# LoRA products of neighbouring up units in the two row halves of TensorE's array

## The chip, the cores and the metric

The kernel runs on the 8 cores of one Trainium2 chip. Each core works on its own 410 tokens, no core waits for another, and the time is that of the slowest core, in microseconds (us). Three runs of the kernel before gave 484.5, 485.85 and 487.47 us; their median is 485.85 us.

## The reference, cut to what matters

Two layers, each a block-sparse projection and a feed-forward part, run over 3,280 tokens of width 1024. The change touches only the last part, a feed-forward layer whose weights are 4-bit codes with one scale for 64 of them, with a LoRA term of rank 16 beside each product:

```python
B, S, D, H, R = (2, 512, 1024, 2752, 16)
w_up = dequant_nf4(w_up_codes, w_up_absmax, (H, D)).T
y1 = x1 @ w_up + b_up + x1 @ w_up_lora_a @ w_up_lora_b
x2 = jax.nn.relu(y1)
w_down = dequant_nf4(w_down_codes, w_down_absmax, (D, H)).T
y2 = x2 @ w_down + b_down + x2 @ w_down_lora_a @ w_down_lora_b
```

## The kernel before, in words

Everything in this part lies transposed: features on the 128 partitions, the core's 410 tokens along the free axis. The hidden width 2752 is cut into 22 **up units** of 128 features (HJ = 22); the odd one, of only 64 features (LAST = 64), is unit 0. The output width 1024 is cut into 8 **down groups** of 128 features, and each takes the hidden chunks in three parts of 8, 8 and 6.

For every up unit TensorE multiplies the unit's unpacked f32 weights with the tokens `xt` in 8 steps k (`up_product`, L1301 to L1315). Each step is an f32 matmul of 128x128 weights on 410 columns, which the trace shows as two instructions, so there are 16 for a unit (L1309). Then `up_rank` (L1317 to L1323) adds the LoRA term in one f16 matmul over 64 rows: its weights `lb` are the LoRA's B, its moving side is `z` = A x, and both lie in partitions 64 to 127 alone. (They hold 64 rows rather than 16 because high and low parts of a number stand in groups of 16 rows of their own.) The sum ends with this matmul, which counts up `used`. Sums go by turns into two PSUM banks, `acc[0]` for even units and `acc[1]` for odd ones.

Unit 0 is special. Its product fills only the lower 64 columns of the array and `la` (the LoRA's A) fills the upper 64, in pairs of matmuls (L1313, L1314); the upper half is z. ScalarE copies it out as f16 (`lora_z`, L1237), VectorE computes its low part (`low_z`, L1290), and only then can the first LoRA matmul run. So TensorE's order is product 0, product 1, LoRA 0, LoRA 1, and from unit 2 on product u, LoRA u. Product u first waits until the ReLU of unit u-2 has emptied the bank.

The LoRA weights come by DMA as f32 (`b_in`, 64 rows of 2816 columns) and are turned into f16 parts in two pieces of 512 and 2304 columns: ScalarE writes the high part (`lora_high`, L1232), VectorE the low one (`lora_low`, L1284).

Beside this runs the unpacking of the 4-bit codes: four bends on ScalarE (L310) and four limits on VectorE (L324) by turns, and a multiplication with the scales on GpSimd (L345). An unpacked unit lies in one of 14 slots until TensorE has used it. The order on each engine is written out by step (`run_steps`, `stages`). In step s ScalarE issues bend 0 of one unit, in step 2 `lora_z`, then bend 3 of an older unit, then the ReLUs (`hidden`, L1255) that `hidden_step` gives to this step, then the other bends. The ReLUs of units 0, 1 and 2 are all in step 3, that of a later unit u in step max(u-2, 1+u+u//5). Each engine keeps strictly to its written order, so a ReLU whose sum isn't finished holds all bends behind it.

After the up units come the down groups (`down`, L1340). Group 0 is interleaved with the second LoRA (`quarters`, L1331; `fold_quarters`, L1338; copies at L1242 and L1247 on ScalarE). Group n from 2 on waits for `output` of group n-2 (L1262), which stands in ScalarE's written order too.

Of the kernel before, what the change touches and what calls it, by code (L numbers as in the profile page):

```python
# [13 lines left out]
F16 = mybir.dt.float16  # L14
BF16 = mybir.dt.bfloat16
I32 = mybir.dt.int32
ALU = mybir.AluOpType
ACT = mybir.ActivationFunctionType
AX = mybir.AxisListType

P = 128
# [5 lines left out]
TOK = TOK_ROWS + TXT_ROWS  # L27
# [4 lines left out]
KC = D // P  # L32
# [6 lines left out]
HJ = -(-HID // P)  # L39
RANK = 16  # L40
# [75 lines left out]
WU = 1.0 / NQ["unit"]  # L116
# [4 lines left out]
LAST = HID - (HJ - 1) * P  # L121
# [1011 lines left out]
def nf4_forward(nc, io, ident32, hs, xt, unpack, lora, out, o_stored):  # L1133
# [7 lines left out]
    SL = 32.0  # L1141
    with ExitStack() as ctx:
        nm = "nf_"
        sb = lambda n, s, d=F32: ctx.enter_context(nc.sbuf_tensor(nm + n, s, d))
# [12 lines left out]
        zs, fold = sb("zs", [P, TOK]), sb("fold", [P, LAST])  # L1157
        lora["b2"] = b2
        la, b_in, bu, bd, a_loaded, b_loaded, b2_loaded, consts = (lora[n] for n in "la b_in bu bd a_loaded b_loaded b2_loaded consts".split())
        lb, z = (sb(n, [P, cols], F16)[LAST:P] for n, cols in (("lb", HJ * P), ("z", TOK)))  # L1160
        acc = [pb(f"acc{i}", [P, HALF]) for i in range(2)]
        (a2_loaded, fold_loaded, b_high, b_ready, bias_ready, z_done, z_high, z_ready, relu_ready, quarters_done, quarters_taken,
         z2_done, z2_ready, o_ready) = (sem(n) for n in (
            "a2_loaded fold_loaded b_high b_ready bias_ready z_done z_high z_ready relu_ready quarters_done quarters_taken "
            "z2_done z2_ready o_ready").split())
        used = unpack["used"]
        FIRST_B = 4 * P
        B_PARTS = [(b_in[:, cols], lb[:, cols]) for cols in (slice(0, FIRST_B), slice(FIRST_B, HJ * P))]
        blk = ctx.enter_context(nc.Block())

        def here(do, lag):
# [3 lines left out]
        def stages(do):  # L1175

            return [here(do[i], LAGS[i]) for i in (0, 3, 2, 1)]
# [11 lines left out]
        def chunk_of(u):  # L1189

            return u - 1 if u else HJ - 1
# [32 lines left out]
        @blk.scalar  # L1224
        def _(act):
            A = nc.scalar.activation

            def lora_high(n, q, i):

                src, dst = B_PARTS[n]  # L1230
                act.wait_ge(b_loaded, 16)
                A(dst, src, ACT.Copy, scale=SL).then_inc(b_high, 1)  # L1232

            def lora_z(t, q, i):

                act.wait_ge(z_done, 1)
                A(z, acc[0][LAST:P, 0:TOK], ACT.Copy, scale=WU / SL).then_inc(z_high, 1)  # L1237

            def take_quarters(t, q, i):

                act.wait_ge(quarters_done, 1)
                A(zs[:], acc[1][:, 0:TOK], ACT.Copy, scale=WU).then_inc(quarters_taken, 1)  # L1242

            def lora_z2(t, q, i):

                act.wait_ge(z2_done, 1)
                A(x2[LAST:P, HJ - 1], acc[1][LAST:P, 0:TOK], ACT.Copy).then_inc(z2_ready, 1)  # L1247

            def hidden(u, q, i):

                rows, j = slice(0, P if u else LAST), chunk_of(u)
                if u == 0:
                    act.wait_ge(bias_ready, 1)
                act.wait_ge(used, u + 1)
                A(x2[rows, j], acc[q][rows, 0:TOK], ACT.Relu, scale=1.0 / WU ** 2, bias=bu_scaled[rows, j:j + 1]).then_inc(relu_ready, 1)  # L1255

            def output(n, q, i):

                act.wait_ge(used, UP_UNITS + PARTS * (n + 1))
                if n >= 2:  # L1260
                    act.wait_ge(o_stored[q], 16 * i)
                A(o[q][:], acc[q][:, 0:TOK], ACT.Identity, bias=bd[:, n:n + 1]).then_inc(o_ready, 1)  # L1262

            lora_high(0, 0, 0)
            bends = stages(unpack["bend"])
            run_steps([bends[0], (-2, 1, lora_z), bends[1], by_step(hidden_step, HJ, hidden), *bends[2:], (-3, 1, lambda n, q, i: lora_high(1, q, i)),
                       (-last_step - 2, 1, take_quarters), (-last_step - 3, 1, lora_z2), by_step(out_step, KC, output)])

# [4 lines left out]
        @blk.vector  # L1273
        def _(dve):
            v = nc.vector
            dve.wait_ge(consts, 16 * 2)
            v.tensor_scalar(bu_scaled[:], bu[:], 1.0 / WU, None, ALU.mult).then_inc(bias_ready, 1)

            def lora_low(n, q, i):

                low = slice(96 - LAST, 96 - LAST + RANK)
                src, dst = B_PARTS[n]
                dve.wait_ge(b_high, n + 1)
                v.scalar_tensor_tensor(out=dst[low], in0=src[low], scalar=SL, in1=dst[low], op0=ALU.mult, op1=ALU.subtract).then_inc(b_ready, 1)  # L1284

            def low_z(t, q, i):

                low = slice(0, RANK)
                dve.wait_ge(z_high, 1)
                v.scalar_tensor_tensor(out=z[low], in0=acc[0][LAST:LAST + RANK, 0:TOK], scalar=WU / SL, in1=z[low],  # L1290
                                       op0=ALU.mult, op1=ALU.subtract).then_inc(z_ready, 1)

            lora_low(0, 0, 0)
            limits = stages(unpack["limit"])
            run_steps([limits[0], (-2, 1, low_z), *limits[1:], (-3, 1, lambda n, q, i: lora_low(1, q, i))])

        @blk.tensor
        def _(pe):
            mm = nc.tensor.matmul

            def up_product(u):  # L1301

                y = acc[u % 2][:, 0:TOK]
                w = unpack["weights"](u)
                if u >= 2:
                    pe.wait_ge(relu_ready, u - 1)
                if u:
                    for k in range(KC):
                        mm(y, w[:, k * P:(k + 1) * P], xt[:, k], start=(k == 0), stop=False)  # L1309
                    return  # L1310
                pe.wait_ge(a_loaded, 16)
                for k in range(KC):
                    mm(y[0:LAST], w[:, k * P:k * P + LAST], xt[:, k], start=(k == 0), stop=False)  # L1313
                    last = mm(y[LAST:P], la[:, k], xt[:, k], start=(k == 0), stop=(k == KC - 1))  # L1314
                last.then_inc(z_done, 1)  # L1315

            def up_rank(u):  # L1317

                if u == 0:
                    pe.wait_ge(z_ready, 1)  # L1320
                pe.wait_ge(b_ready, 1 if u * P < FIRST_B else 2)
                n = P if u else LAST
                mm(acc[u % 2][0:n, 0:TOK], lb[:, u * P:u * P + n], z, start=False, stop=True).then_inc(used, 1)  # L1323

            def quarters():

# [36 lines left out]
                            c = COUNT[t]  # L1363
                            mm(y[:, FIRST[t]:FIRST[t] + c], hs[0:c, t, n * P:(n + 1) * P], ident32[0:c, 0:c], is_transpose=True, start=False, stop=False)  # L1364

            up_product(0)
            up_product(1)
            up_rank(0)
            up_rank(1)
            for u in range(2, HJ):  # L1370
                up_product(u)
                up_rank(u)
            for n in range(KC):
                down(n)

# [1 line left out]
def build(nc, io, out):  # L1377

    with ExitStack() as ctx:
        keep = lambda n, s, d=F32: ctx.enter_context(nc.sbuf_tensor(n, s, d))  # L1380
# [7 lines left out]
        xt = w_gu.rearrange("p a k n -> p (a k n)").bitcast(F32)[:, 0:KC * TOK].rearrange("p (k t) -> p k t", k=KC)  # L1388
        lora = {n: ctx.enter_context(nc.semaphore("lora_" + n)) for n in "a_loaded b_loaded b2_loaded consts".split()}
        unpack = unpacker(nc, ctx, io, offs, [w_attn0[:, k] for k in range(KC)], lora)  # L1390
        take = carve(unpack["spare_space"])
        lora.update(la=take([KC, P - LAST]), b_in=take([HJ * P])[LAST:P], bu=keep("bu", [P, HJ]), bd=keep("bd", [P, KC]))

        def load_lora():

# [88 lines left out]
```

## Time and profile before

| what | value |
|---|---|
| median of three runs | 485.85 us |
| the profiled execution | 485.56 us, of which 483.8 us are the span of its slowest core, core 3 |
| spans of the eight cores | 477.6 to 483.8 us |
| TensorE busy (matmul) | 416.0 us, 86% of the span |
| VectorE, ScalarE, GpSimd busy | 333.1, 300.4 and 190.5 us |

The span is the time from the first to the last instruction of a core. The profile shows one execution. A busy TensorE is not one at its peak: matmuls overlap and their ends are modelled, so distances between starts say more than durations.

### The profile page before, as it was taken

The page shows a single profiled execution, that of the slowest core. Times are in us where ns is not written, and L with a number is a line of the kernel's source. Part 1 is how long each engine was busy: PE and PEld are TensorE (multiplying, and loading weights), DVE is VectorE, ACT ScalarE, POOL GpSimd, SP SyncE. Part 2 cuts the span into 40 slices and gives each one's busy share as a digit, 9 for nine tenths or more (in the row PEclk, how much of TensorE's full clock was granted, in tenths as well). Part 3 has the DMA queues.
Part 4 walks back from the last instruction along what each step waited for, and adds up shares of the span by engine and source line. Part 5 has one row for each costly group of instructions (what it writes and reads, how often), then busy time and mean ns, then how long its engine had stood idle before and what let it go on. Part 6 is the DMA issues. An engine that isn't in the chain of part 4 may idle for free.

```text
span 483.8 us, 4884 instructions; the slowest of 8 cores (477.6 to 483.8 us)
## 1 busy us (share of the span) xinstructions
PE 416.0 (86%) x1686; PEld 217.7 (45%) x1686; DVE 333.1 (69%) x454; ACT 300.4 (62%) x366; POOL 190.5 (39%) x128
## 2 busy tenths in 40 slices
PE   0225988997689999378999999999999899999996
PEld 0213653443344454234555555555545455555553
DVE  2899826548889966565699898897988994910000
ACT  0799129655547446374899898988979994810000
POOL 3110004599677470503055354453553552520000
PEclk9999998999999999678999999999999999999999
DMA  5999999985000042578168999877785975000000
GB/s 143 311 281 249 169 231 322 306 218 176 4 0 0 1 112 64 146 177 232 53 177 221 219 212 206 215 214 203 196 236 171 232 198 129 17 18 1 17 17 17
DMA packets 25673, 73.95 MB, mean 153 GB/s; under 512 B 4192, under 2 KB 7648, under 8 KB 25584
## 3 DMA queue, kind: packets, MB, share of 16 engines
q1 hardware_dynamic: 23040, 70.50, 54.2%
q0 software_dynamic: 2608, 3.15, 4.7%
q8 instruction: 13, 0.21, 0.2%
q14 instruction: 12, 0.10, 0.1%
HBM read 75.10 MB, written 1.68 MB: 159 GB/s over the span
## 4 chain that ended last, share of the span: by engine, by line
PE 48%; DVE 4%; ACT 3%; issue 1%
PE nf_acc L1309 24%; PE nf_acc L1355 21%; DVE nf_work L324 3%; ACT nf_work L310 3%; PE nf_acc L1323 1%; PE nf_acc L1331 1%; PE nf_acc L1364 1%; DVE w_attn L324 1%; ACT nf_o L1262 0%; PE nf_acc L1338 0%; ACT nf_lb L1232 0%; ACT nf_x L1255 0%; ACT nf_z L1237 0%; ACT nf_x L1247 0%
## 5 line engine op out<-in xcount | busy, mean ns | idle before, releaser
L324 DVE SCALAR_TENSOR_TENSOR nf_work<-nf_codes,nf_work 128x1024 f32<-128x1024 int32 (+1 forms) x114 | 126.6, 1167 | 18.0 <-ACT nf_work L310 17.8
L310 ACT ACTIVATE nf_work<-nf_work,offs 128x1024 f32<-128x1024 f32 (+1 forms) x126 | 128.6, 1059 | 3.0 <-DVE nf_work L324 2.2
L1309 PE MATMUL nf_acc<-w_gu,w_attn 128*128 128x410 f32 x240 | 88.4, 521 | 1.7 <-ACT nf_x L1255 1.7
L345 POOL TENSOR_TENSOR w_attn<-w_attn,un_pool 128x1024 f32<-128x1024 f32 x18 | 42.4, 2355 | 68.8 <-DVE w_attn L324 67.2
L1355 PE MATMUL nf_acc<-nf_x,w_attn 128*128 128x410 f32 x176 | 61.7, 508 | 1.2 <-ACT nf_o L1262 1.2
L1309 PEld LDWEIGHTS nf_acc<-w_gu,w_attn 128*128 128x128 f32 x240 | 45.0, 192 | 38.5 <-issue 36.6
L1355 PE MATMUL nf_acc<-nf_x,un_pool 128*128 128x410 f32 x176 | 62.0, 508 | 0.0
L1096 PE MATMUL ly_pO<-w_attn,ly_xnt 128*128 128x512 f32 x128 | 58.1, 609 | 3.4 <-ACT hs L610 2.6
L1355 PEld LDWEIGHTS nf_acc<-nf_x,w_attn 128*128 128x128 f32 x176 | 33.0, 190 | 27.7 <-issue 25.8
L1355 PEld LDWEIGHTS nf_acc<-nf_x,un_pool 128*128 128x128 f32 x176 | 32.9, 190 | 26.3 <-issue 25.6
L1262 ACT ACTIVATE nf_o<-nf_acc,bd 128x410 f32<-128x410 f32 x8 | 4.8, 602 | 61.9 <-PE nf_acc L1355 54.8
L310 ACT ACTIVATE nf_work<-nf_codes,offs 128x1024 f32<-128x1024 int32 (+1 forms) x38 | 41.5, 1093 | 0.7 <-DVE w_attn L324 0.4
L979 POOL TENSOR_TENSOR ly_mv<-ly_mv,ly_mhalf 128x1 f32<-128x1 f32 x16 | 10.8, 674 | 74.7 <-DVE ly_mv L797 74.6
L1096 PEld LDWEIGHTS ly_pO<-w_attn,ly_xnt 128*128 128x128 f32 x128 | 24.4, 195 | 32.9 <-issue 28.6
L1309 PE MATMUL nf_acc<-w_gu,un_pool 128*128 128x410 f32 x96 | 34.7, 513 | 0.0
L398 PE MATMUL ly_pT<-ly_qgT,ones_blocks 128*128 128x32 f32 (+1 forms) x18 | 4.7, 370 | 34.0 <-ACT ly_qgT L392 29.1
L1092 PE MATMUL ly_pO<-w_attn,ly_xnt 128*128 128x512 f32 x64 | 30.8, 636 | 0.0
L791 DVE BATCH_NORM_STATS2 ly_st<-hs 128x6 f32<-128x512 f32 x32 | 20.5, 681 | 14.1 <-ACT hs L610 8.5
L324 DVE SCALAR_TENSOR_TENSOR w_attn<-nf_codes,nf_work 128x1024 f32<-128x1024 int32 (+1 forms) x20 | 23.2, 1159 | 9.5 <-ACT nf_work L310 9.5
L324 DVE SCALAR_TENSOR_TENSOR un_pool<-un_pool 128x1024 f32<-128x1024 int32 x12 | 22.9, 1931 | 8.3 <-ACT un_pool L310 8.0
L310 ACT ACTIVATE un_pool<-un_pool,offs 128x1024 f32<-128x1024 f32 (+1 forms) x16 | 18.2, 1145 | 15.7 <-DVE un_pool L324 10.0
L345 POOL TENSOR_TENSOR un_pool<-un_pool 128x1024 f32<-128x1024 f32 x7 | 16.5, 2358 | 25.1 <-DVE un_pool L324 25.1
(186 smaller groups left out, 580.7 us busy)
## 6 DMA issues: line engine op xcount, KB each, us to landing
nf_codes<-in_codes SPq DMA_DIRECT2D x30, 512.0 KB, 5.8
un_pool<-in_absmax SPq DMA_DIRECT2D x50, 256.0 KB, 4.7
w_attn<-in_am SPq DMA_DIRECT2D x16, 512.0 KB, 12.1
w_attn<-in_aw SPq DMA_DIRECT2D x16, 512.0 KB, 10.5
nf_absmax<-in_absmax SPq DMA_DIRECT2D x26, 256.0 KB, 5.4
nf_codes<-in_codes SPq DMA_DIRECT2D x8, 384.0 KB, 4.2
un_pool<-in_codes SPq DMA_DIRECT2D x4, 512.0 KB, 9.6
w_attn<-in_codes SPq DMA_DIRECT2D x4, 512.0 KB, 7.3
```

The costliest lines, as they stand in the source:

```text
L310: nc.scalar.activation(work[:, 0:n], (codes if i == 0 else work)[:, 0:n], ACT.Prelu, scale=scale, bias=offs[:, i:i + 1], alpha=leak).then_ ...
L324: nc.vector.scalar_tensor_tensor(out=(slots[u % len(slots)] if last else work)[:, 0:n], in0=codes[:, 0:n], scalar=offset, in1=work[:, 0:n] ...
L345: nc.gpsimd.tensor_tensor(top, top, absmax[:, 0:n], ALU.mult).then_inc(unpacked, 1)
L791: last = v.bn_stats(st[:, 6 * half:6 * half + 6], hs[:, t, HALF * half:HALF * (half + 1)])
L979: G.tensor_tensor(mv[n][t][:, 3:4], mv[n][t][:, 2:3], mhalf[:], ALU.pow).then_inc(root_ready[n], 1)
L1092: last = mm(o[:, half], x[:, k], w[:, k, HALF * half:HALF * (half + 1)], start=(k == 0), stop=(k == KC - 1))
L1096: last = mm(o[:, half], x[:, k], w[:, k, HALF * half:HALF * (half + 1)], start=(k == 0), stop=(k == KC - 1))
L1309: mm(y, w[:, k * P:(k + 1) * P], xt[:, k], start=(k == 0), stop=False)
L1323: mm(acc[u % 2][0:n, 0:TOK], lb[:, u * P:u * P + n], z, start=False, stop=True).then_inc(used, 1)
L1331: last = mm(acc[1][g:g + 2 * RANK, 0:TOK], la2[rows, j], x2[rows, j], start=(j < 4), stop=(j >= HJ - 4))
L1355: last = mm(y, w[:, k * P:(k + 1) * P], x2[:, j], start=(j == 0), stop=(j == HJ - 1))
L1364: mm(y[:, FIRST[t]:FIRST[t] + c], hs[0:c, t, n * P:(n + 1) * P], ident32[0:c, 0:c], is_transpose=True, start=False, stop=False)
```

## The change

The LoRA rows of the odd units move into partitions 0 to 63, those of the even units stay in 64 to 127; `lb` and its input become 128 rows of 1408 columns (rearranged on the host by `up_lora`). `z` gets a second copy in partitions 0 to 63, made by VectorE after `low_z`. A new function `up_ranks(u)` issues the LoRA matmuls of units u and u+1 one behind the other, into the two banks, after the product of the even unit u. The sum of an odd unit so begins with the LoRA matmul and ends with the product, and counts `used` there. For units 0 and 1 the pair stands inside the product of unit 1, ahead of its last two steps k. ScalarE's and VectorE's pieces of the LoRA weights have half the columns; VectorE computes the low part in two instructions for each piece, one for each half of the rows.

```diff
-        lb, z = (sb(n, [P, cols], F16)[LAST:P] for n, cols in (("lb", HJ * P), ("z", TOK)))
+        lb, z = sb("lb", [P, HJ // 2 * P], F16), sb("z", [P, TOK], F16)
...
-        FIRST_B = 4 * P
-        B_PARTS = [(b_in[:, cols], lb[:, cols]) for cols in (slice(0, FIRST_B), slice(FIRST_B, HJ * P))]
+        FIRST_B = 2 * P
+        B_PARTS = [(b_in[:, cols], lb[:, cols]) for cols in (slice(0, FIRST_B), slice(FIRST_B, HJ // 2 * P))]
...
-                A(z, acc[0][LAST:P, 0:TOK], ACT.Copy, scale=WU / SL).then_inc(z_high, 1)
+                A(z[LAST:P], acc[0][LAST:P, 0:TOK], ACT.Copy, scale=WU / SL).then_inc(z_high, 1)
...
-                low = slice(96 - LAST, 96 - LAST + RANK)
                 src, dst = B_PARTS[n]
                 dve.wait_ge(b_high, n + 1)
-                v.scalar_tensor_tensor(out=dst[low], in0=src[low], scalar=SL, in1=dst[low], op0=ALU.mult, op1=ALU.subtract).then_inc(b_ready, 1)
+                for low in (slice(2 * RANK, 3 * RANK), slice(LAST + 2 * RANK, LAST + 3 * RANK)):
+                    last = v.scalar_tensor_tensor(out=dst[low], in0=src[low], scalar=SL, in1=dst[low], op0=ALU.mult, op1=ALU.subtract)
+                last.then_inc(b_ready, 1)
...
-                low = slice(0, RANK)
+                low = slice(LAST, LAST + RANK)
                 dve.wait_ge(z_high, 1)
-                v.scalar_tensor_tensor(out=z[low], in0=acc[0][LAST:LAST + RANK, 0:TOK], scalar=WU / SL, in1=z[low],
+                v.scalar_tensor_tensor(out=z[low], in0=acc[0][low, 0:TOK], scalar=WU / SL, in1=z[low],
                                        op0=ALU.mult, op1=ALU.subtract).then_inc(z_ready, 1)
+                dve.wait_ge(z_ready, 1)
+                v.tensor_copy(z[0:LAST], z[LAST:P]).then_inc(z_ready, 1)
...
+            rows_of = lambda u: slice(0, LAST) if u % 2 else slice(LAST, P)
+
             def up_product(u):
 
                 y = acc[u % 2][:, 0:TOK]
                 w = unpack["weights"](u)
-                if u >= 2:
+                if u == 0:
+                    pe.wait_ge(a_loaded, 16)
+                    for k in range(KC):
+                        mm(y[0:LAST], w[:, k * P:k * P + LAST], xt[:, k], start=(k == 0), stop=False)
+                        last = mm(y[LAST:P], la[:, k], xt[:, k], start=(k == 0), stop=(k == KC - 1))
+                    last.then_inc(z_done, 1)
+                    return
+                if u >= 2 and u % 2 == 0:
                     pe.wait_ge(relu_ready, u - 1)
+                odd = u % 2 == 1
+                for k in range(KC):
+                    if u == 1 and k == KC - 2:
+                        up_ranks(0)
+                    last = mm(y, w[:, k * P:(k + 1) * P], xt[:, k], start=(k == 0 and (not odd or u == 1)), stop=(k == KC - 1 and odd))
+                if odd:
+                    last.then_inc(used, 1)
+
+            def up_ranks(u):
+
+                pe.wait_ge(z_ready, 2)
+                pe.wait_ge(b_ready, 1 if u // 2 * P < FIRST_B else 2)
                 if u:
-                    for k in range(KC):
-                        mm(y, w[:, k * P:(k + 1) * P], xt[:, k], start=(k == 0), stop=False)
-                    return
-                pe.wait_ge(a_loaded, 16)
-                for k in range(KC):
-                    mm(y[0:LAST], w[:, k * P:k * P + LAST], xt[:, k], start=(k == 0), stop=False)
-                    last = mm(y[LAST:P], la[:, k], xt[:, k], start=(k == 0), stop=(k == KC - 1))
-                last.then_inc(z_done, 1)
-
-            def up_rank(u):
-
-                if u == 0:
-                    pe.wait_ge(z_ready, 1)
-                pe.wait_ge(b_ready, 1 if u * P < FIRST_B else 2)
-                n = P if u else LAST
-                mm(acc[u % 2][0:n, 0:TOK], lb[:, u * P:u * P + n], z, start=False, stop=True).then_inc(used, 1)
+                    pe.wait_ge(relu_ready, u)
+                for v in (u, u + 1):
+                    n = P if v else LAST
+                    last = mm(acc[v % 2][0:n, 0:TOK], lb[rows_of(v), u // 2 * P:u // 2 * P + n], z[rows_of(v)], start=(v > u > 0), stop=(v == u))
+                    if v == u:
+                        last.then_inc(used, 1)
...
-            up_product(0)
-            up_product(1)
-            up_rank(0)
-            up_rank(1)
-            for u in range(2, HJ):
+            for u in range(0, HJ, 2):
                 up_product(u)
-                up_rank(u)
+                if u:
+                    up_ranks(u)
+                up_product(u + 1)
...
-        lora.update(la=take([KC, P - LAST]), b_in=take([HJ * P])[LAST:P], bu=keep("bu", [P, HJ]), bd=keep("bd", [P, KC]))
+        lora.update(la=take([KC, P - LAST]), b_in=take([HJ // 2 * P]), bu=keep("bu", [P, HJ]), bd=keep("bd", [P, KC]))
...
+    def up_lora(w):
+
+        w = w.reshape(P - LAST, HJ // 2, 2, P)
+        return c(np.concatenate([w[:, :, 1], w[:, :, 0]], 0)).reshape(P, HJ // 2 * P)
```

## Rows read from the trace of the kernel before

**Rows 1.** Spans and granted clock of two cores.

```profile
core 3: 483.8 us, clock 0.979
...
core 5: 483.1 us, clock 0.982
```

**Rows 2.** Page, part 4: shares of the chain by line.

```profile
PE nf_acc L1309 24%; PE nf_acc L1355 21%; DVE nf_work L324 3%; ACT nf_work L310 3%; PE nf_acc L1323 1%; PE nf_acc L1331 1%; PE nf_acc L1364 1%; DVE w_attn L324 1%; ACT nf_o L1262 0%; PE nf_acc L1338 0%; ACT nf_lb L1232 0%; ACT nf_x L1255 0%; ACT nf_z L1237 0%; ACT nf_x L1247 0%
```

**Rows 3.** Chain that ended last, by time: start us, us, what.

```profile
236.70 0.28 PE nf_acc L1323
236.98 5.71 PE nf_acc L1309 x16
...
344.46 0.28 PE nf_acc L1323
...
361.82 0.85 PE nf_acc L1338 x2
...
383.37 0.61 ACT nf_o L1262
...
384.03 5.78 PE nf_acc L1355 x16
...
390.46 15.17 PE nf_acc L1355 x44
```

**Rows 4.** Timeline, first units: start us, us, engine, line ... [idle before <-releaser].

```profile
214.43 0.51 PE L1313 MATMUL nf_acc<-w_gu,w_attn 128*64 128x410 f32 x1
...
214.45 0.51 PE L1314 MATMUL nf_acc<-w_gu,un_pool 128*64 128x410 f32 x1
...
215.23 5.78 PE L1309 MATMUL nf_acc<-w_gu,w_attn 128*128 128x410 f32 x16
...
220.94 0.10 PEld L1323 LDWEIGHTS nf_acc<-nf_z,nf_lb 64*64 64x64 f16 x1 [0.59 <-issue]
...
221.23 0.09 PEld L1323 LDWEIGHTS nf_acc<-nf_z,nf_lb 64*128 64x128 f16 x1 [0.19 <-issue]
...
223.27 7.45 PE L1309 MATMUL nf_acc<-w_gu,w_attn 128*128 128x410 f32 x16 [1.69 <-ACT nf_x L1255]
```

**Rows 5.** Timeline, TensorE's weight loads around the LoRA matmul of unit 15.

```profile
307.69 0.19 PEld L1309 LDWEIGHTS nf_acc<-w_gu,w_attn 128*128 128x128 f32 x1 [0.15 <-issue]
...
308.47 0.09 PEld L1323 LDWEIGHTS nf_acc<-nf_z,nf_lb 64*128 64x128 f16 x1 [0.59 <-issue]
...
308.75 0.30 PEld L1309 LDWEIGHTS nf_acc<-w_gu,w_attn 128*128 128x128 f32 x2 [0.18 <-issue]
```

**Rows 6.** Timeline, VectorE ahead of the first ReLU.

```profile
208.12 0.18 DVE L1277 TENSOR_SCALAR nf_bu_scaled<-bu 128x22 f32<-128x22 f32 x1 [7.33 <-PEq L62]
...
209.91 1.23 DVE L324 SCALAR_TENSOR_TENSOR nf_work<-w_attn,nf_work 128x1024 f32<-128x1024 int32 x1 [0.45 <-ACT nf_work L310]
...
218.20 0.58 DVE L1290 SCALAR_TENSOR_TENSOR nf_z<-nf_acc,nf_z 16x410 f16<-16x410 f32 x1
```

**Rows 7.** Waits: who waited for whom, us in total, times, longest.

```profile
ACT nf_x L1255 <- PE nf_acc L1323: 16.8, 9, 7.4
```

**Rows 8.** Timeline, ScalarE: a ReLU, and the second LoRA's last copy.

```profile
222.53 1.09 ACT L1255 ACTIVATE nf_x<-nf_acc,nf_bu_scaled 64x410 f32<-64x410 f32 x2
...
252.10 0.59 ACT L1255 ACTIVATE nf_x<-nf_acc,nf_bu_scaled 128x410 f32<-128x410 f32 x1
...
332.81 0.60 ACT L1255 ACTIVATE nf_x<-nf_acc,nf_bu_scaled 128x410 f32<-128x410 f32 x1 [1.57 <-PE nf_acc L1323]
...
362.69 0.51 ACT L1247 ACTIVATE nf_x<-nf_acc 64x410 f32<-64x410 f32 x1 [3.04 <-PE nf_acc L1338]
```

**Rows 9.** Line 1232 (high part of LoRA weights): durations min/median/max.

```profile
L1232 ACT ACTIVATE nf_lb<-un_pool x2: 627/1374/2121, 208.1 to 233.6; 64x512 f16<-64x512 f32 x1, 64x2304 f16<-64x2304 f32 x1
```

**Rows 10.** Timeline, GpSimd finishing unit 6.

```profile
240.94 2.35 POOL L345 TENSOR_TENSOR w_attn<-w_attn,un_pool 128x1024 f32<-128x1024 f32 x1 [13.97 <-DVE w_attn L324]
```

**Rows 11.** Windows: us, TensorE busy (instructions), granted clock, DMA share, GB/s.

```profile
223.30:230.70 7.40, 7.40 (x17) 0.77 0.84 221
```

More of the change, by code:

```diff
@@ L1461 @@
                                     down_units(A["L1_ffn_w_down_absmax"].reshape(D, HID // NFB).T, P // NFB)])),
-        "ula": chunks(thrice(A["L1_ffn_w_up_lora_a"].T).T), "ulb": c(np.roll(pad_rows(thrice(A["L1_ffn_w_up_lora_b"]).T, HJ * P), P, axis=0).T),
+        "ula": chunks(thrice(A["L1_ffn_w_up_lora_a"].T).T), "ulb": up_lora(np.roll(pad_rows(thrice(A["L1_ffn_w_up_lora_b"]).T, HJ * P), P, axis=0).T),
         "dla": chunks(pad_rows(pad_rows(A["L1_ffn_w_down_lora_a"].T, 2 * RANK).T, HJ * P)), "dlb": c(A["L1_ffn_w_down_lora_b"]),
```

## The prediction

> **What bounds the kernel now.** I read the list of cores first: core 3 sets the time with 483.8 us, core 5 is 0.7 behind it [rows 1]. The page's chain by line comes next: 24% and 21% of the span are products of the up units and of the down groups, every other line has 3% or less [rows 2]. The chain in order of time then shows where: from unit 2 on it doesn't leave TensorE until the middle of the down groups. It is a regular pattern of 16 instructions of product and one of LoRA, 18 periods from the LoRA of unit 3 (236.70) to that of unit 21 (344.46), thus 107.76 / 18 = 5.987 us each [rows 3]. So in this stage every us taken from TensorE's own stream counts, unless another engine comes to set the pace.
>
> There are two places where TensorE waits: 1.69 us ahead of unit 2, for the ReLU of unit 0 [rows 4], and shortly before 384.03, where down group 2 waits for the output of group 0, which ScalarE starts at 383.37 [rows 3].
>
> **What a LoRA matmul costs.** In the down groups 44 product instructions take 15.17 us, 0.345 each [rows 3]. Sixteen of them take 5.516, so of the period of 5.987 the LoRA takes 0.471 us. The weight loads show what is in it: the last load of the product is at 307.69, 0.78 ahead of the LoRA's load at 308.47, which is not pulled forward as the product's loads are; after it the next product's load at 308.75 comes 0.28 later [rows 5]. Streaming is the smaller part of the 0.47; the rest is getting out of one shape of matmul and back into the other. Two LoRA matmuls in a row share this: those of units 0 and 1 are only 0.29 apart now, although they use the same rows [rows 4].
>
> **The pairs of units 2 to 21.** The change leaves the number of matmuls as it is, but makes 20 of these detours 10. Saved: 10 x 0.471, less what the second matmul of each pair costs. No row shows two matmuls in the two row halves. Bounds for the second one:
> - 0.02 us, if both run beside each other as the column halves of unit 0 do, 214.43 and 214.45 [rows 4];
> - 0.29 us, if they follow each other as LoRA 0 and 1 do now [rows 4]. A weight load that waits for the other's would cost 0.09 [rows 5], in between.
>
> I take 0.02, since the column halves are the nearest row: two different parts of the array, weights and moving data of different partitions, different sums. 10 x (0.471 - 0.02) = 4.5 us. With 0.29 it is 1.8.
>
> The Trainium skill bears on this: "TensorE: Matmul & The Clock Gate", Part 3 (packing small matmuls), says that matmuls in different row groups run at the same time and adds some 4 ns for each further one. By it the sum would be 10 x 0.467 = 4.7 us rather than 4.5; the trace has it for column halves only, at 20 ns.
>
> **Units 0 and 1.** The pair inside product 1 saves TensorE about the 0.27 between 0.29 and 0.02, but product 2 starts when the ReLU of unit 0 is done, and TensorE already stands for 1.69 us there [rows 4]. That ReLU at 222.53 [rows 8] directly follows bends; it does not wait for TensorE, so counting `used` earlier doesn't bring it forward. The saving becomes idle time: 0. What can move this start is the chain of ScalarE and VectorE ahead of it:
> - The first high part has 256 instead of 512 columns. From 627 ns for 512 and 2121 for 2304 [rows 9], 0.83 ns a column, this is 0.21 us less at the head of ScalarE's chain. VectorE's low part becomes two instructions, some 0.2 longer; it falls into an idle time of 0.45 before 209.91 [rows 6].
> - The new copy of z (64 x 410, f16) stands on VectorE behind `low_z`, with a wait for `low_z` itself. Queued behind it are the limits, for which ScalarE's bends wait, and so the ReLU. Bounds: 0.18 us (a 128 x 22 instruction) and 0.58 (`low_z` with its 410 columns) [rows 6]. I take 0.4 with the handover.
>
> Together -0.21 to +0.4, I take 0. Does the pair find z ready? `low_z` ends at 218.78, the copy by 219.0 to 219.4. TensorE comes to it after 12 of the 16 instructions of product 1, 215.23 + 0.1 + 12 x 0.345 = 219.47. Just ready; if it's late by some tenths, the 1.69 idle takes that too.
>
> **Who could come to set the pace.** With 11.52 us for two units (2 x 5.516 + 0.49), the pair of unit u stands at 230.72 + 11.52 (u - 2) / 2.
> - Waits moved: the pair of u needs the ReLU of u - 1. The closest is that of unit 5, which ScalarE runs at 252.10 because VectorE paces it there [rows 8]; the pair of 6 comes at 253.76, 1.1 us after its end. The other ReLUs have more.
> - Weights: unit 6 is finished by GpSimd at 243.29 [rows 10], product 6 would start at 248.1. After that unpacking gains on TensorE.
> - ScalarE: in nine places it waits for TensorE with a ReLU, 16.8 us, and without the 7.4 of unit 2 still 9.4 [rows 7]. TensorE gives back 4.5 of these. So ScalarE stays ahead and its work moves forward with TensorE; at unit 19 it waits 1.57 [rows 8].
> - The second piece of LoRA weights has half the columns too: ScalarE saves some 0.96 by the slope above, VectorE needs about 0.15 more. The pair of 4 needs it at 242.2 and it is done by 238. It saves nothing on TensorE.
> - The wait at 384.03: the output of group 0 stands behind 20.7 us of bends and limits that begin with the copy at 362.69, for which ScalarE waits 3.04 us for TensorE [rows 8]. TensorE reaches this 4.5 earlier. ScalarE, which follows the ReLU of unit 19, reaches it some 3.9 earlier (product 19 starts at 323.2; the period of 5.987 puts it at 326.8 now, and its `used` no longer waits 0.3 for a LoRA). Its slack falls to about 2.4; the copy, the output and everything behind move by the full 4.5.
>
> From 384.03 to the end TensorE runs without a stop and nothing is changed.
>
> **Sum.** 4.5 + 0 + 0 = 4.5 us off a profiled execution of 485.56 (span 483.8 and 1.8 around it): 481.1. It lies 0.3 below the median of 485.85; 4.5 off that is 481.3, which I forecast. Own range 480.2 to 482.3.
>
> **Rivals.**
> - *The halves don't run beside each other* (14%). For it: the present pair at 0.29, and no row of row halves. Against: unit 0's column halves. Second matmul 0.09 to 0.29: saved 3.8 to 1.8, time 482.0 to 484.0, at 0.29 it is 484.0.
> - *ScalarE keeps its time* (7%). If bends and limits, not ReLUs, pace ScalarE after unit 19, the copy comes at 362.69 - 3.04, and only 3.0 us pass through to the output of group 0. 482.8. Against: 9.4 us of waits for TensorE.
> - *Changing between row halves costs a detour of its own* (6%), the slower side. If TensorE empties itself between the two matmuls of a pair and once more before the full array, the second costs as much as a whole detour. It decides at 0.471 us for the second matmul: above it the kernel is slower, by 1 us for each 0.1. With 0.471 and the 0.34 that one more instruction takes to run through, 0.81, it is 10 x 0.34 = 3.4 slower, 489.2. For it: LoRA loads are never pulled forward [rows 5]. Against: 0.29 between the present two, where even the widths differ (64 and 128 columns).
> - *Nothing comes of it* (4%): another core or an engine's phase swallows it, 485 to 486. A single effect could add or hide 1.7 us: core 3 needed 7.45 us for the product after its idle time where 5.78 is normal [rows 4], with a granted clock of 0.77 of full speed over it [rows 11], part of it at 1.2 GHz, the lower of the two levels, right after the idle 1.69. Without it core 5 would lead, 0.7 lower; the idle time stays, so I count on neither.
>
> **Numbers.** Forecast 69%. Half a percent, about what a measurement of this kernel can tell from no change, is 2.4 us: 483.4. Faster: the forecast nearly whole, ScalarE's case, two thirds of the first rival: 0.82. Same: the rest of that, the last case: 0.12. Slower: 0.06. Range 480.0 to 484.0; it takes in both bounds of the second matmul, and leaves out the slower rival and half of "nothing".
>
> **What would show it.** Weight loads of the two LoRA matmuls about 0.02 apart in ten places, and from the pair of unit 2 to that of unit 20 103.7 us (9 x 11.52) where it is 107.8 now. Down group 0 4.5 us nearer to the start of product 2. ReLU of unit 0 at an unchanged distance from the start of the stage, TensorE idle 1.7 to 2.1 ahead of unit 2. The copy for the second LoRA still waiting over 2 us for TensorE, group 2 waiting as before. I am wrong if the two loads are 0.1 us or more apart, if TensorE waits for a ReLU or for z inside the up units, or if the wait of group 2 grows.

## The result and the profile after

The changed kernel took 481.08 us as the median of five runs, the kernel before 485.85. Two of the five, at 522 and 525, ran with a lowered clock on one die; the other three are 478.63, 479.70 and 481.08, and every ratio and interval in this document leaves such executions out, while the medians are over all. The ratio is 0.9889, with an interval of 0.9852 to 0.9926, so about 5.4 us (3.6 to 7.2) were gained. In a second measurement it was 478.59 against 485.31, ratio 0.9886 (0.9828 to 0.9944). Forecast were 481.3 and a range of 480.0 to 484.0. That 481.08 lies so near 481.3 is partly luck: the median of the three is 479.70, 0.3 below the range, and the forecast gain of 4.5 us stands against the 5.4 of the ratio.

The page of the changed kernel, TensorE's busy row and the chain by line:

```profile
PE 412.0 (86%) x1686; PEld 216.9 (45%) x1686; DVE 329.8 (69%) x457; ACT 298.7 (62%) x366; POOL 189.8 (40%) x128
...
PE nf_acc L1323 23%; PE nf_acc L1369 21%; DVE nf_work L324 3%; ACT nf_work L310 2%; PE nf_acc L1345 1%; PE nf_acc L1378 1%; DVE w_attn L324 1%; PE nf_acc L1335 1%; ACT nf_o L1262 0%; PE nf_acc L1352 0%; ACT nf_x L1255 0%; ACT nf_z L1237 0%; ACT nf_lb L1232 0%; ACT nf_x L1247 0%
```

The product of the up units has become line L1323, that of the down groups L1369, the LoRA matmuls L1335. The chain has the same shape as before [rows 2].

The chain that ended last, in order of time, core 4 (start us, us, what):

```profile
224.99 5.75 PE nf_acc L1323 x16
230.74 0.28 PE nf_acc L1335 x2
231.02 11.22 PE nf_acc L1323 x32
242.24 0.28 PE nf_acc L1335 x2
...
334.27 0.28 PE nf_acc L1335 x2
334.55 5.71 PE nf_acc L1323 x16
340.26 5.52 PE nf_acc L1369 x16
...
357.13 0.85 PE nf_acc L1352 x2
...
378.69 0.61 ACT nf_o L1262
...
379.35 5.78 PE nf_acc L1369 x16
...
385.78 15.17 PE nf_acc L1369 x44
```

The LoRA matmuls now come in twos, 0.28 in the chain for both as before for one [rows 3]. From the pair of unit 2 to that of unit 20 it is 334.27 - 230.74 = 103.53 us, 11.503 for two units. Less 32 product instructions of 0.3448 (15.17 us for 44 of them) this leaves 0.47: **the whole price of one detour, and nothing for the second matmul**. At the other end, group 2 waits as before, 1.24 us ahead of the product at 379.35.

The profiled executions need care: their spans differ by 4.5 us (483.8 and 479.3), and that this is the forecast sum is chance. The slowest core is another one, its stage begins 2 us later (product 0 at 210.24 instead of 208.27), and the spell at lower clock is missing. So I compare stretches: from the first matmul of product 0 to the first of down group 0, on every core, from the timelines of TensorE.

Before, this is 134.70 to 134.72 us on six cores, 134.89 on core 7 and 136.40 on core 3, whose product 2 took 7.45 us [rows 4]. After, it is 129.85 to 129.86 on five cores and 129.92, 129.96 and 130.27 on the others: 4.84 us less. From the start of down group 0 to the end of the span it is 138.9 to 139.3 before and 138.5 to 139.8 after. The gain all lies between, as forecast.

The first units on core 4 after the change (start us, us, engine, line, operation):

```profile
219.82 0.58 DVE L1291 SCALAR_TENSOR_TENSOR nf_z<-nf_acc,nf_z 16x410 f16<-16x410 f32 x1
...
220.44 0.27 DVE L1294 COPY nf_z<-nf_z 64x410 f16<-64x410 f16 x1
...
222.15 0.10 PEld L1335 LDWEIGHTS nf_acc<-nf_z,nf_lb 64*64 64x64 f16 x1 [0.59 <-issue]
...
222.44 0.09 PEld L1335 LDWEIGHTS nf_acc<-nf_z,nf_lb 64*128 64x128 f16 x1 [0.18 <-issue]
...
224.24 1.09 ACT L1255 ACTIVATE nf_x<-nf_acc,nf_bu_scaled 64x410 f32<-64x410 f32 x2
...
224.99 5.75 PE L1323 MATMUL nf_acc<-w_gu,w_attn 128*128 128x410 f32 x16 [0.62 <-ACT nf_x L1255]
...
230.66 0.10 PEld L1335 LDWEIGHTS nf_acc<-nf_z,nf_lb 64*128 64x128 f16 x2 [0.59 <-issue]
```

### The profile page after: what moved, and what is told of

It is laid out like the page before. It is cut to its first block, busy times and chain, and to the rows that moved or that the text cites. A ratio compares the mean times of both kernels' runs of the same rounds, so it can differ in the third digit from the quotient of the medians.

```text
span 479.3 us, 4887 instructions; the slowest of 8 cores (471.5 to 479.3 us)
## 1 busy us (share of the span) xinstructions
PE 412.0 (86%) x1686; PEld 216.9 (45%) x1686; DVE 329.8 (69%) x457; ACT 298.7 (62%) x366; POOL 189.8 (40%) x128
## 3 DMA queue, kind: packets, MB, share of 16 engines
HBM read 75.10 MB, written 1.68 MB: 160 GB/s over the span
## 4 chain that ended last, share of the span: by engine, by line
PE 48%; DVE 4%; ACT 3%; issue 1%
PE nf_acc L1323 23%; PE nf_acc L1369 21%; DVE nf_work L324 3%; ACT nf_work L310 2%; PE nf_acc L1345 1%; PE nf_acc L1378 1%; DVE w_attn L324 1%; PE nf_acc L1335 1%; ACT nf_o L1262 0%; PE nf_acc L1352 0%; ACT nf_x L1255 0%; ACT nf_z L1237 0%; ACT nf_lb L1232 0%; ACT nf_x L1247 0%
## 5 line engine op out<-in xcount | busy, mean ns | idle before, releaser
L310 ACT ACTIVATE nf_work<-nf_work,offs 128x1024 f32<-128x1024 f32 (+1 forms) x126 | 128.8, 1062 | 3.5 <-DVE nf_work L324 2.9
L1323 PE MATMUL nf_acc<-w_gu,w_attn 128*128 128x410 f32 x240 | 85.5, 511 | 0.6 <-ACT nf_x L1255 0.6
L345 POOL TENSOR_TENSOR w_attn<-w_attn,un_pool 128x1024 f32<-128x1024 f32 x18 | 43.5, 2419 | 64.3 <-DVE w_attn L324 59.6
L1369 PE MATMUL nf_acc<-nf_x,w_attn 128*128 128x410 f32 x176 | 61.8, 508 | 1.2 <-ACT nf_o L1262 1.2
L1369 PE MATMUL nf_acc<-nf_x,un_pool 128*128 128x410 f32 x176 | 61.9, 508 | 0.0
L1323 PEld LDWEIGHTS nf_acc<-w_gu,w_attn 128*128 128x128 f32 x240 | 44.6, 189 | 37.5 <-issue 36.1
L1096 PE MATMUL ly_pO<-w_attn,ly_xnt 128*128 128x512 f32 x128 | 56.5, 595 | 2.3 <-ACT hs L610 2.0
L1369 PEld LDWEIGHTS nf_acc<-nf_x,w_attn 128*128 128x128 f32 x176 | 33.0, 190 | 27.7 <-issue 25.8
L1369 PEld LDWEIGHTS nf_acc<-nf_x,un_pool 128*128 128x128 f32 x176 | 33.0, 190 | 26.4 <-issue 26.4
L1323 PE MATMUL nf_acc<-w_gu,un_pool 128*128 128x410 f32 x96 | 34.0, 510 | 0.0
L1092 PE MATMUL ly_pO<-w_attn,ly_xnt 128*128 128x512 f32 x64 | 30.4, 628 | 0.0
L324 DVE SCALAR_TENSOR_TENSOR un_pool<-un_pool 128x1024 f32<-128x1024 int32 x12 | 19.7, 1657 | 7.3 <-ACT un_pool L310 7.1
```

What stands on the lines that cost most here:

```text
L310: nc.scalar.activation(work[:, 0:n], (codes if i == 0 else work)[:, 0:n], ACT.Prelu, scale=scale, bias=offs[:, i:i + 1], alpha=leak).then_ ...
L324: nc.vector.scalar_tensor_tensor(out=(slots[u % len(slots)] if last else work)[:, 0:n], in0=codes[:, 0:n], scalar=offset, in1=work[:, 0:n] ...
L345: nc.gpsimd.tensor_tensor(top, top, absmax[:, 0:n], ALU.mult).then_inc(unpacked, 1)
L1092: last = mm(o[:, half], x[:, k], w[:, k, HALF * half:HALF * (half + 1)], start=(k == 0), stop=(k == KC - 1))
L1096: last = mm(o[:, half], x[:, k], w[:, k, HALF * half:HALF * (half + 1)], start=(k == 0), stop=(k == KC - 1))
L1323: last = mm(y, w[:, k * P:(k + 1) * P], xt[:, k], start=(k == 0 and (not odd or u == 1)), stop=(k == KC - 1 and odd))
```

## The experiments

The stretch from product 0 to down group 0 was read in each kernel for all eight cores. It is steady to a few hundredths on most cores and tells the kernels apart where the total scatters by 1 us and more.

| run | stretch on most cores | all cores | ratio to before (interval) |
|---|---|---|---|
| changed kernel again | 129.86 | 129.84 to 130.06 | 0.9886 (0.9828 to 0.9944) |
| both LoRA matmuls in one half, paired | 131.83 | 131.81 to 131.99 | 0.9948 (0.9924 to 0.9971) |
| two halves, unpaired | 134.45 | 134.44 to 134.74 | 1.0002 (0.9973 to 1.0031) |
| first pair behind product 1 | 129.87 | 129.85 to 130.25 | 0.9897 (0.9856 to 0.9938) |
| first pair in one shape | 129.86 | 129.85 to 129.87 | 0.9889 (0.9844 to 0.9933) |
| 128 rows, unpaired | 128.82 | 128.80 to 129.23 | 0.9872 (0.9820 to 0.9924) |
| 128 rows, paired | 128.81 | 128.80 to 128.83 | 0.9872 (0.9840 to 0.9904) |
| 128 rows, paired, ReLU 0 earlier | 127.80 (three cores) | 127.80 to 128.55 | 0.9856 (0.9836 to 0.9876) |
| no LoRA matmuls | 125.37 | 125.29 to 128.74 | 0.9857 (0.9783 to 0.9931) |

**Pairs, but in one half.**

```diff
-            up_product(0)
-            up_product(1)
-            up_rank(0)
-            up_rank(1)
-            for u in range(2, HJ):
+            for u in range(0, HJ, 2):
                 up_product(u)
-                up_rank(u)
+                if u:
+                    up_ranks(u)
+                up_product(u + 1)
...
+                for v in (u, u + 1):
+                    n = P if v else LAST
+                    last = mm(acc[v % 2][0:n, 0:TOK], lb[:, v * P:v * P + n], z, start=(v > u > 0), stop=(v == u))
```

> The kernel before with the order of the changed one: the LoRA matmuls of units u and u+1 stand one behind the other, the first pair inside product 1, but both use partitions 64 to 127 as before. The stretch from the start of product 2 to the start of down group 0 took 121.5 us before (119.8 without the spell at lower clock) and 115.3 after. Theory (two causes: one detour for two, and the halves run beside each other): the second matmul of a pair costs 0.17 to 0.29 us here instead of 0.01, the stretch is 116.9 to 118.1, the time 482.7 to 484. Rival (the order alone brings it, the row halves nothing): the stretch is 115.3, the time about 481.

It took 481.59 us against 484.62. TensorE's weight loads around a pair in this kernel:

```profile
298.96 0.19 PEld L1312 LDWEIGHTS nf_acc<-w_gu,w_attn 128*128 128x128 f32 x1 [0.15 <-issue]
...
299.74 0.11 PEld L1330 LDWEIGHTS nf_acc<-nf_z,nf_lb 64*128 64x128 f16 x2 [0.59 <-issue]
...
300.19 0.30 PEld L1312 LDWEIGHTS nf_acc<-w_gu,w_attn 128*128 128x128 f32 x2 [0.34 <-issue]
```

Both LoRA loads stand in one row, at 299.74 for 0.11 us, but the product's load comes 0.45 later, where it is 0.28 in the changed kernel (230.66 and 230.94) and before [rows 5]. So the second matmul costs 0.17, the lower end of what was expected. Its weights are loaded at once, so this isn't the load; it is as much as a LoRA matmul takes in the run with full rows below, where nothing but its own streaming seems to be left. The stretch is 2.0 us longer than in the changed kernel; 0.25 of these have another cause, as the next run shows. The pairing alone gives 10 x (0.47 - 0.17) = 3.0 (measured 2.9), the two halves the other 1.7. Both causes of the theory hold, and the pairing is the larger one.

**Two halves, not paired.** `up_product` and `up_rank` as before, with the changed layout of `lb` and `z`:

```diff
+                mm(acc[u % 2][0:n, 0:TOK], lb[rows_of(u), u // 2 * P:u // 2 * P + n], z[rows_of(u)], start=False, stop=True).then_inc(used, 1)
```

> The changed kernel's row halves, copy of z and half-sized pieces of LoRA weights, but each LoRA matmul behind its own product, as before. Theory: 22 detours again, the stretch from product 2 to down group 0 is 119.8 us (20 x 5.99), the time 485 to 486. Rival (the half-sized pieces or the halves alone bring it): the stretch is under 118, the time under 483.5.

484.39 against 484.62: nothing. The halves alone bring nothing in the matmuls. The stretch is 134.45 and not 134.70, and the 0.25 us lie ahead of product 2. ScalarE starts the first high part of the LoRA weights and then the first bend:

```profile
208.10 0.63 ACT L1232 ACTIVATE nf_lb<-un_pool 64x512 f16<-64x512 f32 x1 [1.48 <-PEq L62]
208.75 1.12 ACT L310 ACTIVATE nf_work<-w_attn,offs 128x1024 f32<-128x1024 int32 x1
```

```profile
210.07 0.42 ACT L1232 ACTIVATE nf_lb<-un_pool 128x256 f16<-128x256 f32 x1 [4.39 <-PEq L62]
210.40 1.10 ACT L310 ACTIVATE nf_work<-w_attn,offs 128x1024 f32<-128x1024 int32 x1
```

Before (core 3) the bend starts 0.65 behind the high part, after the change (core 4) 0.33. From this bend to the ReLU of unit 0 it was 13.78 and is 13.84, at 224.24. The same 0.33 and some 0.07 stand in this run; the kernels that keep the old pieces and have no copy of z (both in one half, full rows) have 0.65 and 13.78 on every core where TensorE isn't late. So the smaller piece brings 0.32, and the copy of z together with the split low part takes 0.07 back. In the changed kernel the same 0.25 is in the 4.84; the pairs make the other 4.59.

**The first pair behind product 1.**

```diff
-                    if u == 1 and k == KC - 2:
-                        up_ranks(0)
...
                 up_product(u + 1)
+                if u == 0:
+                    up_ranks(0)
```

> The changed kernel itself, for comparison on the same chip as the three others. From the start of product 0 to that of down group 0 its cores took 129.85 to 130.27 us, before 134.7 (136.4 with the spell at lower clock); the same is expected, and a time 4.5 to 5.5 us below the kernel before.

> The changed kernel with the pair of units 0 and 1 behind product 1, all else as changed. Theory (its place matters only where TensorE comes late to product 1): on cores with 8.0 us or less from product 0 to product 1 the stretch from product 0 to down group 0 stays 129.9 us; on those with over 8.2 it is 0.2 to 0.4 longer than in the changed kernel. Median within 0.5 us of the changed kernel. Rival (the place brings part of the gain on all cores, since the ReLU of unit 0 may start earlier): 130.3 or more on all cores.

The changed kernel came out as in its first run, in the ratio (0.9886 and 0.9889) and in the stretches. The edited one took 479.55, the changed one beside it 478.59, with intervals that overlap widely. The theory's stretches came: 129.85 to 129.89 on six cores, and 130.05 and 130.25 on the two with 8.03 and 8.23 us between product 0 and product 1. In the changed kernel a core with 8.26 has 129.92. So the place inside product 1 is worth 0.2 to 0.3 us where TensorE comes late, nothing elsewhere.

**The first pair in one shape.**

```diff
+                    if v == 1:
+                        for cols in (slice(0, LAST), slice(LAST, P)):
+                            mm(acc[1][cols, 0:TOK], lb[rows_of(1), cols], z[rows_of(1)], start=False, stop=False)
+                        continue
```

> The changed kernel, but the LoRA matmul of unit 1 is two of 64 columns each, so that all of the first pair's have 64 rows by 64 columns. In the changed kernel the first pair's loads are 0.29 us apart, all later pairs' 0.01. Theory (a change of the matmul's shape, 64x64 to 64x128, makes TensorE empty itself between the two): the three loads are within 0.05 us, and from the first of them to the next product's load it is 0.28 us instead of 0.57. Rival (the first pair is slow for another reason, as the position inside an f32 product or the wait): 0.29 between loads remains. Total time as the changed kernel, since the saving goes into TensorE's wait for the ReLU of unit 0.

```profile
219.30 0.10 PEld L1339 LDWEIGHTS nf_acc<-nf_z,nf_lb 64*64 64x64 f16 x1 [0.59 <-issue]
219.31 0.11 PEld L1337 LDWEIGHTS nf_acc<-nf_z,nf_lb 64*64 64x64 f16 x2
219.60 0.30 PEld L1323 LDWEIGHTS nf_acc<-w_gu,w_attn 128*128 128x128 f32 x2 [0.18 <-issue]
```

Three loads within 0.01 us, and the product's 0.30 later; with 64x64 and 64x128 columns it was 0.29 between the first two (222.15 and 222.44 above). The change of shape is what costs. The stretch didn't move, as the saving goes into the wait ahead of product 2.

**LoRA over all 128 rows.**

```diff
+            nc.gpsimd.memset(z_all[0:LAST], 0.0).then_inc(zeros, 1)
+            nc.gpsimd.memset(lb_all[0:LAST], 0.0).then_inc(zeros, 1)
...
-                mm(acc[u % 2][0:n, 0:TOK], lb[:, u * P:u * P + n], z, start=False, stop=True).then_inc(used, 1)
+                mm(acc[u % 2][0:n, 0:TOK], lb_all[:, u * P:u * P + n], z_all[:], start=False, stop=True).then_inc(used, 1)
```

> The kernel before, its order unchanged, but each LoRA matmul runs over all 128 partitions; the lower 64 rows of its weights and of z are zeros that GpSimd writes once. Theory (the 0.47 us is for the change between 128 and 64 rows): the LoRA's weights are loaded ahead as a product's are, it costs 0.17 to 0.20 us, the stretch is 110.3 + 20 x 0.19 = 114.1 us, the time about 480. Rival (it is the change between f32 and f16, whatever the rows): the load is not pulled forward, 0.47 us stay, the stretch is 119.8, the time 485 to 486.

478.07 against 484.62. Its weight loads around the LoRA matmul, and its chain:

```profile
296.64 0.19 PEld L1312 LDWEIGHTS nf_acc<-w_gu,w_attn 128*128 128x128 f32 x1 [0.15 <-issue]
296.99 0.10 PEld L1327 LDWEIGHTS nf_acc<-nf_z,nf_lb 128*128 128x128 f16 x1 [0.16 <-issue]
...
297.33 0.36 PEld L1312 LDWEIGHTS nf_acc<-w_gu,w_attn 128*128 128x128 f32 x2 [0.25 <-issue]
```

```profile
223.50 5.75 PE nf_acc L1312 x16
229.25 0.17 PE nf_acc L1327
229.43 5.51 PE nf_acc L1312 x16
...
337.30 0.17 PE nf_acc L1327
337.48 5.51 PE nf_acc L1359 x16
```

The LoRA's load stands 0.35 after the one before it, in the rhythm of the product's loads, and the matmul takes 0.17 in the chain instead of 0.28. Units 2 to 21 take 337.48 - 223.50 = 113.98 us (expected 114.1). Twice as many rows, half of them zeros, and 0.17 us instead of 0.47: **the price was the change from 128 rows to 64 and back, not the work and not the change between f32 and f16.** (In the timelines, from product 2 to down group 0, the saving is 5.9 us for 20 matmuls, thus 0.30 each.) This simple edit gains more (5.9 us of stretch) than the change does (4.8). "TensorEngine Tiling (Array Packing)" of the Trainium skill, section Key Properties, says that changing the tiling mode drains TensorE while a change of tile does not; this case's traces agree and give the size, 0.30 us for the way into 64 rows and back, 0.29 between the two shapes of the first pair.

**Full rows and pairs.**

> LoRA matmuls over all 128 partitions with zeros in the lower 64 rows (0.17 us each in the run with every LoRA behind its own product), now in the changed kernel's order: pairs, the first inside product 1. Theory (pairing saves only the change of shape, which is gone): 0.17 us for each LoRA as without pairs, the stretch from product 2 to down group 0 is 114.0 us as there, and from product 0 to down group 0 128.8 on most cores; time 1 us below the changed kernel. Rival (pairing brings something of its own, as one wait instead of two): the stretch is under 113.5 us.

```profile
228.48 0.35 PE nf_acc L1334 x2
228.83 11.03 PE nf_acc L1315 x32
239.86 0.35 PE nf_acc L1334 x2
```

0.35 for two, so 0.17 each as without pairs, and the stretch is 128.81. Pairing has no worth of its own. It took 478.65 us, beside 478.59 for the changed kernel; a difference of 1 us in the stretch doesn't show between two medians of so few runs, only in the stretches.

**The ReLU of unit 0 one bend earlier.**

```diff
-            run_steps([bends[0], (-2, 1, lora_z), bends[1], by_step(hidden_step, HJ, hidden), *bends[2:], ...
+            run_steps([bends[0], (-2, 1, lora_z), (-3, 1, lambda n, q, i: hidden(0, 0, 0)), bends[1], by_step(lambda n: hidden_step(n + 1), HJ - 1, lambda n, q, i: hidden(n + 1, (n + 1) % 2, (n + 1) // 2)), *bends[2:], ...
```

> The full-row LoRA matmuls in pairs (128.8 us from product 0 to down group 0 on all cores), and the ReLU of unit 0 one bend earlier in ScalarE's order, ahead of bend 3 of its step. Theory (TensorE's wait ahead of product 2, 0.5 to 1.6 us, is for the bends in front of this ReLU): product 2 starts up to 1.1 us earlier, until TensorE itself is the limit; the stretch is 127.7 to 128.4 us by core, the time 6 to 7 us below the kernel before. Rival (the bend that moves back makes VectorE and the weights of a later unit late): the stretch stays 128.8 or grows.

> The kernel before with full-row LoRA matmuls, each behind its own product, run again beside the version above. 128.8 us from product 0 to down group 0, as in its first run; time 5.5 to 6.5 us below the kernel before, 0.3 to 1 above the version above.

480.02 us against 487.24, the lowest ratio of the versions that compute the whole result, 0.9856 (0.9836 to 0.9876), 7.0 us, though the intervals of the other full-row versions overlap it. The full rows alone took 481.50 there, with a ratio of 0.9863 (0.9840 to 0.9887); the profiled execution of that run took 549.79 us, so the expected stretch of 128.8 could not be read a second time. With the earlier ReLU the stretch is 127.80 on the three cores where product 2 still waits (1.0 less), and 127.96 to 128.55 on the five where less than 0.1 us of that wait is left. That is as expected but for one core, 128.55 instead of at most 128.4. This version beats the kernel before clearly; against the changed kernel it is 1.3 to 2.1 us in the stretch, while the intervals of their ratios overlap.

**No LoRA matmuls at all.**

> Leaves out the 22 LoRA matmuls of the up units (the LoRA term of the up product is missing). Theory (TensorE sets the pace, and ScalarE has 9.4 us of waits in hand): 20 x 0.471 = 9.4 us less in the stretch, 110.3 us, and nearly all of it at the end: 476 to 477, down group 2 waits no more than 2 us for the output of group 0. Rival (ScalarE's or VectorE's written order takes over the pace on the way): the stretch or the wait of group 2 is longer by some us, the time 478 to 481.

476.37 us against 484.62; the four executions took 475.49, 475.56, 477.19 and, the profiled one, 482.14. On seven cores the stretch is 9.33 us shorter (expected 9.4; 9.31 to 9.41 by core) and group 2 waits 1.24 us as always. Core 1, ScalarE's copy for the second LoRA and its waits for the up units' sums:

```profile
350.47 0.51 ACT L1247 ACTIVATE nf_x<-nf_acc 64x410 f32<-64x410 f32 x1 [1.98 <-PE nf_acc L1331]
...
ACT nf_x L1255 <- PE nf_acc L1309: 6.4, 2, 5.4
```

The copy still waits 1.98 us for TensorE, where it was 3.04 before and 2.46 after the change, and the ReLUs behind unit 2's wait 6.4 - 5.4 = 1.0 us, where it was 9.4. So TensorE still sets the pace there, with little in hand on ScalarE's side. Core 3 of the profiled execution lost time:

```profile
305.93 27.80 PE L1309 MATMUL nf_acc<-w_gu,w_attn 128*128 128x410 f32 x80 [0.22 <-ACT nf_x L1255]
336.33 7.43 PE L1348 MATMUL nf_acc<-nf_x,un_pool 128*128 128x410 f32 x16 [2.60 <-ACT nf_x L1255]
...
379.29 7.47 PE L1348 MATMUL nf_acc<-nf_x,w_attn 128*128 128x410 f32 x16 [3.18 <-ACT nf_o L1262]
```

```profile
ACT nf_work L310 <- DMA nf_codes<-in_codes: 11.2, 12, 1.5
```

Its ScalarE waited 12 times for codes from memory, 11.2 us in all, waits that appear neither in the kernel before nor on the other seven cores here, and TensorE then waited 0.22, 2.60 and 3.18 us for ReLUs and the output. It lost 3.4 us in the stretch and 5 behind it. The theory holds on seven cores. On core 3 it wasn't the rival's written order that took over the pace but late codes; why they came late on one core of one execution, and whether the missing LoRA matmuls had a part in it, is open.

## Why the prediction was right, and where it wasn't

**The detour and its sharing** held. The 0.471 us per LoRA, read as "getting out of one shape of matmul and back", were confirmed by the run with full rows. The pairs were to bring 4.5 and brought 4.59.

**The second matmul** was set at 0.02 by the column halves of unit 0; it costs 0.00 to 0.01 us. The rule of the Trainium skill beside it ("TensorE: Matmul & The Clock Gate", Part 3: about 4 ns for each further tile) fits: the pair's loads are one row of 0.10 us at 230.66. The upper bound, 0.29, was read off another thing: the first two LoRA matmuls are 0.29 apart because their widths differ, not because they share rows: in the run with the first pair in one shape the loads are within 0.01. Sharing rows costs 0.17. I had named the differing widths as a point against the slower rival, when they were the cause of the 0.29.

**Units 0 and 1.** Here a step failed, without harm to the sum. "The pair inside product 1 saves TensorE about the 0.27 between 0.29 and 0.02": it doesn't, the two are 0.29 apart after the change too (222.15 and 222.44). And the idle time ahead of unit 2, forecast at 1.7 to 2.1 us, has shrunk, since the pair saves nothing there and product 2 starts 0.25 earlier: it is 0.62 on core 4, and 1.24 on core 0, which reaches product 1 as early (6.96 us) as core 3 did before with its 1.69. The 1.69 was itself the longest of the eight cores, the others had 0.57 to 1.58.

The start of product 2 hangs on the ReLU of unit 0 on all eight cores, before and after: its first load stands 0.71 or 0.72 behind the ReLU's start. But "it does not wait for TensorE" was read on core 3 and is not so everywhere. Core 2 of the changed kernel:

```profile
214.16 0.51 ACT L1237 ACTIVATE nf_z<-nf_acc 64x410 f16<-64x410 f32 x1 [0.54 <-PE nf_acc L1314]
...
219.74 0.19 PEld L1323 LDWEIGHTS nf_acc<-w_gu,w_attn 128*128 128x128 f32 x1 [0.15 <-issue]
219.85 0.60 ACT L1255 ACTIVATE nf_x<-nf_acc,nf_bu_scaled 64x410 f32<-64x410 f32 x1
220.56 0.30 PEld L1323 LDWEIGHTS nf_acc<-w_gu,w_attn 128*128 128x128 f32 x2 [0.63 <-issue]
```

Here ScalarE waits 0.54 us for product 0 before it can copy z, and all bends up to the ReLU stand behind this copy. Product 0 took TensorE 8.62 us on this core, with a granted clock of 0.65 over it, and 6.96 on core 0 with 0.81. TensorE still waits for the ReLU, 0.82 from the last load of product 1 to the first of product 2 instead of 0.34. With the pair behind product 1 the ReLU of unit 0 waits for the LoRA matmul too, 0.39 us on the core with 8.23; that is what the pair's place saves, up to 0.3 us.

The forecast 0 for the start of the stage was 0.25 too small. The shorter first piece brings 0.32 instead of 0.21: the bend behind it comes nearer by more than the piece's own duration shrinks (0.63 to 0.42). And the copy of z lasts 0.27 us, between the bounds of 0.18 and 0.58, but with the split low part it costs the chain 0.07 and not 0.4. z was in time: on core 0, the earliest, the copy ended at 213.40 and the pair's first load stands at 214.23.

**ScalarE keeps up** held. Units 18 and 19, and the copy of the second LoRA, on ScalarE after the change:

```profile
323.08 0.60 ACT L1255 ACTIVATE nf_x<-nf_acc,nf_bu_scaled 128x410 f32<-128x410 f32 x1 [1.54 <-PE nf_acc L1335]
...
328.79 0.60 ACT L1255 ACTIVATE nf_x<-nf_acc,nf_bu_scaled 128x410 f32<-128x410 f32 x1 [1.30 <-PE nf_acc L1323]
...
358.00 0.51 ACT L1247 ACTIVATE nf_x<-nf_acc 64x410 f32<-64x410 f32 x1 [2.46 <-PE nf_acc L1352]
```

The ReLUs still wait for TensorE, 1.54 and 1.30 us, and the copy waits 2.46 where 2.4 were forecast and 3.04 stood before [rows 8]. So all 4.6 us passed to the output of group 0 and to the end. The run without LoRA takes another 4.7 us off TensorE, and on seven cores the copy still waits 1.98 us.

**The rivals.** That the halves don't run beside each other was not the case; with both matmuls in one half 1.7 us of the gain are lost. A detour of its own between the halves doesn't exist if both matmuls have one shape; between two shapes it does, 0.29, well under the 0.47 from which the kernel would have been slower. The spell at lower clock, which the prediction left out of the sum, was absent after the change; that alone is 1.7 us of core 3's stretch, and the forecast was subtracted from the execution that had it.

## What to carry to other kernels

Before packing small matmuls into parts of the array, look at what stands around them: between full-array matmuls a 64-row matmul cost 0.47 us, the same one filled up with zeros to 128 rows 0.17. Packing shares the change of shape, filling up avoids it, and for two matmuls packing then has nothing left to save (0.47 against 0.35 us). More than two in one detour were not tried; by these figures an estimate is that four packed ones, if each further one costs nothing, would again be cheaper than four filled up, 0.47 against about 0.7. To compare versions that differ by 1 us on eight cores, take the stretch of one stage core by core, not the total.

## What was unexpected of the hardware

The change between f32 and f16 costs nothing that these runs can show: a full-row f16 matmul of 410 columns took 0.17 us between f32 ones, its weight load pulled forward, and the second of two in a row took as much (0.35 for both). Two shapes with equal rows, 64x64 and 64x128, already cost 0.29 us between them. And TensorE's instructions ran at half their pace for a while after waits of 1.69 us (before, core 3), 2.60 and 3.18 (without LoRA, core 3), 1.7 us lost each time, with a granted clock of 0.77 or 0.78 over the product, part of it at 1.2 instead of 2.4 GHz. But waits of 1.68 (full rows, core 4) and of 1.70, 1.79 and 2.15 us (without LoRA, cores 5, 6 and 0) passed without it, at a granted clock of 1.00, and so did every 1.24 us ahead of group 2 in the kernels before and after. Such a wait can cost 1.7 us more than itself; its length alone doesn't tell.
